# Row decay behind the product of queries and state, squares accumulated on ScalarE, two inversions split between VectorE and GpSimd

## Chip, cores and metric

One Trainium2 chip. The kernel runs on 8 cores; each core computes 256 of the 2048 output tokens and reads 512 tokens (the 256 before its own for the state; cores that hold the first half of a sequence get zeros there). The cores do not talk to each other. The time is the device time in us of the slowest core; of several runs the median is given.

## The reference

```python
xn = layernorm(x)                                  # x: 4 x 512 x 256
qkv = silu(causal_dwconv(xn @ qkv_w.T, conv_w))    # 4 taps
q, k, v = split(qkv)                               # 16 query heads, 4 key/value heads of 128
q = l2norm(q) * 128 ** -0.5;  k = l2norm(k)
alpha = exp(log_sigmoid(xn @ gk_w.T) / 16);  beta = sigmoid(xn @ b_w.T)
for t in tokens:                                   # per head, state S: 128 x 128
    S = S * alpha[t]
    S = S + outer(k[t], (v[t] - k[t] @ S) * beta[t])
    o[t] = q[t] @ S
o = o * rsqrt(mean(o * o) + 1e-5) * out_norm_w * silu(xn @ g_w.T)
s = o @ o_w.T
f = bitlinear(sigmoid(bitlinear(xn, w1)) * bitlinear(xn, w2), w3)   # ternary weights
out = x + s * silu(f)
```

## The kernel before

The recurrence is computed in chunks of 128 tokens. A core goes through 4 groups (n = 0 to 3, one key/value head with its 4 query heads each) of 4 chunks (c = 0 to 3; two before its own tokens, two of its own). Matrices are 128 x 128 in float32; a tile of 512 columns holds the 4 heads.

Per group: projections `P`, convolution (`Ca`, `Cb`, `Cc`: three taps on VectorE = DVE, the first on ScalarE = ACT), SiLU (`H`), gate (`G`), transposed keys and values (`TK`, `TV`), key norms (`SK`: reduce on DVE, power and products on GpSimd = POOL; their square `rk2` lets DVE's Gram columns `GR` run), decays between tokens of a chunk (`E`: product on PE, exponential on ACT), and the blocks of the triangular matrix (`BB`, DVE).

The triangular matrices of a group (16 of 128 x 128) are inverted in 32 x 32 blocks along the diagonal, all at once: the blocks go through DRAM into another layout (`BO`, `BI`), 31 steps of substitution follow (`IV`, two instructions a step, each waiting for the one before; step s works on s // 2 + 1 rows of 31 - s), and the inverses go back through DRAM (`SI`, `PI`). Groups 0 and 3 are inverted on DVE, groups 1 and 2 on POOL. The blocks are then merged to 64 and to 128 (`Lt` on DVE, `Lc`, `Ld`, `Le`, `Lf` on PE with copies on ACT and DVE; `Tc` on POOL copies a turned block).

The recurrence over chunks: `Ra` (PE: keys with state; DVE: right-hand side), `Rb` (PE: inverse with it; ACT: scaled copy), `Rc` (PE: output = queries with state + decayed scores with the solution), `Rd` (PE: update; DVE: decayed state plus update; for chunk 0 a copy on ACT). The queries of `Rc` were multiplied beforehand by the decay from the chunk's start to their token: `QR` spreads the cumulated logarithms over the partitions with a product on PE, ACT takes the exponential into `er`, POOL multiplies `QT` by it. The output is copied to `OB` and squared in its bank by ACT, summed by DVE (`Rs`), and normed: `FN` (DVE, then a power on POOL), `FS` (DVE: times factor and gate), `OT` (PE transposes, ACT copies), `OUT` (PE, into one bank for all groups). `QK` are queries with keys, weighed on DVE; `SQ` the norms of queries. `W` are filler products on PE. `Fsum`, `Fth`, `Ft`, `Fu`, `Fd` are the feed-forward part, `Zlog`, `Zdec`, `Zsplit` the decays.

What every engine does, in which order, is written out by hand in `ORDER`: one list for each of the four engines and for SyncE's DMA queue (SP), with entries stage.group (`Rc3.1`: chunk 3 of group 1). Engines run their lists in order and wait for semaphores. A list `HOME` gives each PE product one of 7 PSUM banks; a product waits until the bank's last tenant is freed.

## Time and profile before

| | us |
|---|---|
| median of 3 runs (239.51 to 241.19) | 240.61 |
| the profiled execution | 239.78 |
| its span on the slowest core, 7 | 237.6 |
| spans of all cores | 231.7 to 237.6 |
| PE, DVE, ACT, POOL busy in the span | 197.9, 174.6, 132.7, 102.3 |

The profile is one execution on the slowest core. The span runs from the first to the last instruction; the execution's own time has 2.2 us more around it. Times in the rows are us from the span's start. Idle time of an engine matters only where the next link of the chain waits for that engine.

### The profile page before, as it was taken

To read this page: it belongs to the slowest core of one execution; us is meant where nothing else is said; L and a number is where in the kernel's file an instruction comes from. 1 tells how busy PE (TensorE), PEld (TensorE's weight loads), DVE (VectorE), ACT (ScalarE), POOL (GpSimd) and SP (SyncE) were. 2 spreads that over 40 slices of the span, in tenths; PEclk is the share of its full clock that TensorE was granted. 3 is DMA by queue.
4 is the path that set the end of the run, shared out by engine and by line. 5 is a ranking of instruction groups with operands and counts; after the bars stand their busy time and mean duration, and the time that the engine had idled before them with its cause. 6 is when DMAs were issued, how large, how long until landed. Compare 5 with 4: busy or idle time off the path is not lost. (4 is left out here: it accounts for less than half of the span.)

```text
span 237.6 us, 4325 instructions; the slowest of 8 cores (231.7 to 237.6 us)
## 1 busy us (share of the span) xinstructions
PE 197.9 (83%) x1439; PEld 141.6 (60%) x1439; DVE 174.6 (73%) x463; ACT 132.7 (56%) x246; POOL 102.3 (43%) x206
## 2 busy tenths in 40 slices
PE   7786997699445899798899996968988889998973
PEld 2334853487323467566586855667655687896662
DVE  4769669897999996985784879889897765435532
ACT  2068698579401458858999811782622775362420
POOL 7646103252005898888888885100002735020200
PEclk9999599799959999999999999999999999999979
DMA  6996005074060472044600037300235000020201
GB/s 123 277 308 229 3 4 132 25 150 125 0 127 7 79 195 88 3 98 89 174 4 4 0 50 172 91 0 3 88 55 126 0 3 1 3 87 1 64 24 44
DMA packets 32641, 18.16 MB, mean 76 GB/s; under 512 B 26924, under 2 KB 28780, under 8 KB 32620
## 3 DMA queue, kind: packets, MB, share of 16 engines
q1 hardware_dynamic: 32620, 17.90, 29.8%
q8 instruction: 11, 0.18, 0.3%
q14 instruction: 10, 0.08, 0.1%
HBM read 15.43 MB, written 2.46 MB: 75 GB/s over the span
## 5 line engine op out<-in xcount | busy, mean ns | idle before, releaser
L993 DVE SCALAR_TENSOR_TENSOR cacc<-bank,cwt,cacc 128x256 f32<-128x256 f32 (+3 forms) x72 | 40.0, 568 | 6.2 <-ACT cacc L818 4.8
L550 PE MATMUL bank<-xnT,wt 128*128 128x259 f32 (+1 forms) x96 | 34.1, 490 | 1.4 <-DMA wt<-in_wa 0.7
L550 PEld LDWEIGHTS bank<-xnT,wt 128*128 128x128 f32 x96 | 18.6, 207 | 10.7 <-issue 6.3
L349 POOL TENSOR_TENSOR blkt<-xall,c 128x126 f32<-128x126 f32 (+22 forms) x31 | 11.2, 360 | 19.7 <-DMA c<-diag 17.7
L627 PE MATMUL bank<-wot,outs 128*128 128x256 f32 x64 | 16.8, 413 | 0.0
L504 POOL COPY T<-T 32x512 f32<-32x512 f32 x4 | 2.4, 600 | 33.2 <-DVE T L1050 33.2
L484 POOL TENSOR_TENSOR fo<-fx,nhalf 128x8 f32<-128x8 f32 x4 | 6.6, 1643 | 22.6 <-DVE fx L1095 22.5
L561 PE MATMUL bank<-wg,xnT 128*128 128x512 f32 x32 | 15.1, 600 | 1.1 <-DVE w L1082 0.7
L818 ACT ACTIVATE cacc<-bank,cwt 128x256 f32<-128x256 f32 (+1 forms) x24 | 12.9, 546 | 4.7 <-PE bank L550 4.0
L771 PE MATMUL bank<-ffn_low 128*128 128x256 bf16 x72 | 9.9, 297 | 5.7 <-DVE raws L1177 5.7
L627 PEld LDWEIGHTS bank<-wot,outs 128*128 128x128 f32 x64 | 12.9, 209 | 2.3 <-issue 0.5
L905 ACT ACTIVATE w<-bank,rk 128x512 f32<-128x512 f32 x8 | 5.5, 685 | 15.1 <-PE bank L703 15.0
L460 POOL TENSOR_TENSOR QT<-QT,er 128x512 f32<-128x512 f32 x8 | 10.1, 1270 | 7.9 <-PE bank L588 7.9
L352 POOL TENSOR_TENSOR xall<-xall,blkt 128x126 f32<-128x126 f32 (+22 forms) x31 | 11.8, 382 | 2.4
L1103 DVE SCALAR_TENSOR_TENSOR outs<-outs,fo,SG 128x128 f32<-128x128 f32 x32 | 9.6, 368 | 4.3 <-POOL fo L484 4.3
L834 ACT ACTIVATE QT<-cacc 128x256 f32<-128x256 f32 x16 | 6.6, 415 | 10.8 <-DVE cacc L993 10.7
L352 POOL TENSOR_TENSOR blkU<-blkU,blkt 128x126 f32<-128x126 f32 (+22 forms) x31 | 11.4, 368 | 2.4
L771 PEld LDWEIGHTS bank<-ffn_low 128*128 128x128 bf16 x72 | 7.4, 106 | 8.2 <-DVE raws L1177 6.0
L349 POOL TENSOR_TENSOR blkt<-blkU,blkB 128x126 f32<-128x126 f32 (+22 forms) x31 | 10.9, 352 | 2.2
L598 PE MATMUL bank<-GX,HX 128*128 128x256 bf16 x32 | 6.4, 303 | 5.3 <-DMA HX<-rows 4.6
L834 ACT ACT_TABLE_LOAD x8 | 10.3, 1283 | 0.2
L561 PEld LDWEIGHTS bank<-wg,xnT 128*128 128x128 f32 x32 | 5.8, 190 | 6.7 <-issue 6.3
(227 smaller groups left out, 526.7 us busy)
## 6 DMA issues: line engine op xcount, KB each, us to landing
wt<-in_wa SPq DMA_DIRECT2D x4, 512.0 KB, 4.3
wg<-in_wgate SPq DMA_DIRECT2D x4, 512.0 KB, 3.6
wot<-in_wo SPq DMA_DIRECT2D x4, 512.0 KB, 4.0
wt<-in_wa SPq DMA_DIRECT2D x4, 256.0 KB, 4.6
diag<-BP SPq DMA_DIRECT2D x16, 64.0 KB, 2.1
blkB<-diag SPq DMA_DIRECT2D x4, 256.0 KB, 3.8
c<-diag SPq DMA_DIRECT2D x4, 256.0 KB, 3.8
U<-tri_d SPq DMA_DIRECT2D x16, 64.0 KB, 2.7
```

The costliest lines, as they stand in the source:

```text
L349: eng.tensor_tensor(t, col, row, ALU.mult).then_inc(sub.sem(n), 1)
L352: eng.tensor_tensor(u, u, t, ALU.subtract).then_inc(sub.sem(n), 1)
L460: pool.tensor_tensor(q, q, er[i][:, :], ALU.mult).then_inc(C["qt"].sem(n), 1)
L484: pool.tensor_tensor(fo[:, :], fx[:, :], nhalf[:, 0:NQ * HG], ALU.pow).then_inc(C["nf"].sem(n), 1)
L550: mm = pe.matmul(bank("P", t, n)[:, 0:SEQ - lo], wt[:, t, kk, :], xnT[:, kk, lo:SEQ], start=(kk == 0), stop=(kk == KD - 1))
L561: mm = pe.matmul(bank("G", i, n)[:, :], xnT[:, kk, c * P:(c + 1) * P], wg[:, kk, :], start=(kk == 0), stop=(kk == KD - 1))
L627: mm = pe.matmul(total[:, i * D:(i + 1) * D], OT[i % 2][:, h * P:(h + 1) * P], wot[:, h, :], start=(n == 0 and i == 0 and h == 0), stop=(n ...
L771: mm = pe.matmul(bank("Fu", m, 0, w)[:, 0:OWN], w12[w][:, kk, m * P:(m + 1) * P], parts[a][:, kk, :], start=(kk == 0 and a == 0), stop=(kk ...
L818: act.activation(cacc[t % 2][:, 0:w - lo], b[:, lo:w], ACT.Identity, scale=cwt[:, n, t, 3:4]).then_inc(C["raw"].sem(n), 1)
L834: act.activation(silu_at(n, t), src, ACT.Silu).then_inc(C["silu"].sem(n), 1)
L993: dve.scalar_tensor_tensor(a, b, cwt[:, n, t, 3 - d:4 - d], a, ALU.mult, ALU.add).then_inc(C["conv"].sem(n), 1)
L1103: last = dve.scalar_tensor_tensor(o, o, fo[:, HG * i + h:HG * i + h + 1], SG[n][:, i * CW + h * P:i * CW + (h + 1) * P], ALU.mult, ALU.mult)
```

## The change

- The row decay leaves the queries. `QR` is gone on PE, ACT and POOL. A new stage `Rq` is the product of plain queries and state, in a bank of its own; ACT copies it to `OB`. `Rc` keeps the scores with the solution alone. DVE (`Rs`) then forms `OB` = `OB` times the decay `eG` (one number a token, so one a partition) plus the bank of `Rc`, one instruction a head; ACT squares `OB` head by head with an accumulator output in place of DVE's reduce. The state's update waits for `Rq` and no longer for `Rc`.
- Inversions of groups 1 and 2: steps 0 to 15 stay on POOL (`IV0` to `IV3`, four steps each), steps 16 to 30 go to DVE. An engine's first step of a group waits until the engine's group before is wholly inverted.
- Small ones: the negated decay has a tile of its own (`nG`), the last decays are read where they are (no copy `dec`), a second sum of key norms (`kq`) is gone.
- All five lists of `ORDER` and `HOME` are new. The core of the diff (of the lists of ACT and DVE the new one alone):

```diff
     pe="""
-        XT0.0 XT1.0 W3.0 Fsum0.0 P0.0 P1.0 P2.0 P3.0 Zlin.0 P4.0 P5.0 Fsum1.0 P0.1 TK.0 Zsum.0 GR.0 P1.1 Zrow.0
-        Fsum2.0 G0.0 G1.0 E0.0 E1.0 QR0.0 TK.1 QR1.0 E2.0 E3.0 W7.0 P2.1 Fu0.0 Fu1.0 E0.1 GR.1 E1.1 Fu2.0 E2.1
-        E3.1 TV.0 P3.1 P4.1 P5.1 W5.0 P0.2 Fu3.0 Fu4.0 Fu5.0 W1.0 SQ0.0 P1.2 Fd0.0 QR0.1 QK0.0 SQ1.0 QK1.0 Fd1.0
-        QK0.1 QR1.1 TK.2 QK1.1 Lc0.0 P2.2 E0.2 E1.2 Ld0.0 GR.2 Le0.0 E2.2 E3.2 SQ0.1 Lf0.0 Rb0.0 G0.1 W4.0 Rd0.0
-        SQ1.1 TV.1 QR0.2 Ra1.0 QR1.2 W2.0 P3.2 Rb1.0 Rd1.0 P4.2 TV.2 Ra2.0 P5.2 P0.3 Rb2.0 E0.3 Lc0.1 E1.3 Rc2.0
-        E2.3 Ld0.1 E3.3 Rd2.0 Le0.1 Ra3.0 P1.3 Rb3.0 P2.3 Lf0.1 P3.3 W0.0 TK.3 Rb0.1 Rc3.0 Rd0.1 GR.3 Ra1.1 G1.1
-        QK0.2 QK1.2 Rb1.1 P4.3 Rd1.1 SQ0.2 Lc0.2 G0.2 Ra2.1 OT0.0 Ld0.2 Rb2.1 OT1.0 Le0.2 P5.3 Rd2.1 Rc2.1 Lf0.2
-        OUT0.0 Rb0.2 G1.2 Rd0.2 TV.3 OUT1.0 Ra3.1 G0.3 Rb3.1 Ra1.2 Rc3.1 QK0.3 Rb1.2 QK1.3 Rd1.2 Lc0.3 QR0.3
-        QR1.3 SQ1.2 Ra2.2 Ld0.3 Rb2.2 Le0.3 Rc2.2 Lf0.3 SQ0.3 Rb0.3 Rd2.2 Rd0.3 OT0.1 OT1.1 Ra1.3 Ra3.2 SQ1.3
-        Rb1.3 Rb3.2 Rd1.3 OUT0.1 Ra2.3 Rc3.2 Rb2.3 OUT1.1 Rc2.3 Rd2.3 OT0.2 Ra3.3 OUT0.2 Rb3.3 OT1.2 W6.0 Rc3.3
-        OUT1.2 G1.3 OT0.3 OT1.3 OUT0.3 OUT1.3""",
+        XT0.0 XT1.0 W0.0 Fsum0.0 P0.0 P1.0 Fsum1.0 P2.0 P3.0 TK.0 Zlin.0 P4.0 W5.0 P5.0 P0.1 GR.0 Zsum.0 G0.0
+        W2.0 Zrow.0 P1.1 G1.0 Fsum2.0 SQ0.0 TK.1 E0.0 E1.0 E2.0 Fu0.0 E3.0 Fu1.0 E0.1 GR.1 E1.1 E2.1 P2.1 Fu2.0
+        QK0.0 Fu3.0 TV.0 Fu4.0 P3.1 SQ1.0 Fu5.0 E3.1 QK1.0 P4.1 P5.1 Fd0.0 Fd1.0 P0.2 W4.0 TV.1 P1.2 P2.2 QK0.1
+        QK1.1 E0.2 TK.2 Lc0.0 SQ0.1 W7.0 E1.2 Ld0.0 GR.2 Le0.0 E2.2 SQ1.1 P3.2 E3.2 Lf0.0 P4.2 Rb0.0 G0.1 Rd0.0
+        P5.2 Ra1.0 P0.3 Rb1.0 P1.3 Rd1.0 TV.2 P2.3 Ra2.0 E0.3 Rq2.0 Rb2.0 Lc0.1 Rd2.0 Rc2.0 Ld0.1 TK.3 Ra3.0
+        Le0.1 E1.3 GR.3 P3.3 E2.3 Rq3.0 Rb3.0 E3.3 Lf0.1 SQ0.2 W1.0 Rb0.1 Rc3.0 P4.3 Rd0.1 QK0.2 TV.3 Ra1.1 G1.1
+        Rb1.1 P5.3 Rd1.1 Lc0.2 Rq2.1 Ra2.1 Ld0.2 OT0.0 G0.2 Le0.2 Rb2.1 OUT0.0 OT1.0 Lf0.2 QK1.2 OUT1.0 Rd2.1
+        Rb0.2 G1.2 Rc2.1 Rd0.2 Ra3.1 Rq3.1 Ra1.2 QK0.3 Rb3.1 Rb1.2 Rc3.1 SQ1.2 Rd1.2 G0.3 Ra2.2 SQ0.3 Lc0.3
+        Rq2.2 Rb2.2 Ld0.3 Rd2.2 Le0.3 Rc2.2 Ra3.2 Lf0.3 Rq3.2 Rb0.3 OT0.1 OT1.1 Rd0.3 Rb3.2 Ra1.3 OUT0.1 Rb1.3
+        Rc3.2 Rd1.3 OUT1.1 Ra2.3 Rq2.3 Rb2.3 OT0.2 SQ1.3 Rd2.3 Rc2.3 W6.0 Ra3.3 QK1.3 OT1.2 Rb3.3 Rq3.3 Rc3.3
+        OUT0.2 OUT1.2 G1.3 W3.0 OT0.3 OT1.3 OUT0.3 OUT1.3""",
...
     act="""
+        XT0.0 Fsum0.0 Fsum1.0 P0.0 P1.0 H0.0 P2.0 H1.0 P3.0 Fsum2.0 H2.0 TK.0 H3.0 Zexp.0 P4.0 P5.0 Zdec0.0 H4.0
+        P0.1 Fsum3.0 H5.0 P1.1 G0.0 G1.0 H0.1 Zdec1.0 E0.0 E1.0 E2.0 Fu0.0 E3.0 TK.1 Fu1.0 E0.1 E1.1 SQ0.0 E2.1
+        P2.1 Fu2.0 Fu3.0 H1.1 TV.0 Fu4.0 Fu5.0 H2.1 E3.1 P3.1 P4.1 Fd0.0 Fd1.0 H3.1 P5.1 H4.1 P0.2 H5.1 P1.2
+        SQ1.0 TV.1 H0.2 P2.2 TK.2 Lc0.0 Lc1.0 H1.2 E0.2 E1.2 Ld0.0 Ld1.0 E2.2 Le0.0 Le1.0 E3.2 SQ0.1 Lf0.0 Lf1.0
+        Rb0.0 P3.2 H2.2 Rd0.0 P4.2 H3.2 P5.2 SQ1.1 Rb1.0 H4.2 P0.3 H5.2 G0.1 P1.3 Rb2.0 TV.2 Lc0.1 Lc1.1 H0.3
+        Rq2.0 H1.3 P2.3 Ld0.1 Ld1.1 TK.3 E0.3 P3.3 Le0.1 Le1.1 E1.3 Rb3.0 Rq3.0 E2.3 E3.3 Lf0.1 Rb0.1 Rc2.0
+        Rc3.0 Rd0.1 H2.3 SQ0.2 P4.3 Rb1.1 G1.1 H3.3 P5.3 Lf1.1 Lc0.2 Lc1.2 OT0.0 TV.3 Ld0.2 Ld1.2 G0.2 Le0.2
+        Rq2.1 Rb2.1 Le1.2 OT1.0 Lf0.2 Lf1.2 H4.3 Rb0.2 G1.2 Rd0.2 H5.3 Rq3.1 Rb3.1 Rb1.2 Rc2.1 SQ1.2 G0.3 Rc3.1
+        Lc0.3 Lc1.3 Rb2.2 SQ0.3 Ld0.3 Ld1.3 Le0.3 Le1.3 Lf0.3 Rb0.3 OT0.1 OT1.1 Rd0.3 Rq2.2 Rq3.2 Lf1.3 Rb3.2
+        Rb1.3 Rc2.2 Rc3.2 Rb2.3 SQ1.3 Rq2.3 OT0.2 Rb3.3 Rq3.3 OT1.2 Rc2.3 Rc3.3 G1.3 OT0.3 OT1.3""",
...
     dve="""
+        XT1.0 Fth0.0 Ft0.0 Ca0.0 Cb0.0 Cc0.0 Fth1.0 Ca1.0 Cb1.0 Cc1.0 Ca2.0 Cb2.0 Cc2.0 Ca3.0 Cb3.0 Cc3.0
+        Zlog0.0 Ft1.0 Zlog1.0 Ca4.0 Cb4.0 Cc4.0 Ca5.0 SK.0 Cb5.0 Zdec0.0 Cc5.0 Zsplit.0 Ca0.1 GR.0 Cb0.1 Fth2.0
+        Cc0.1 Ft2.0 BB0.0 BB1.0 BB2.0 BB3.0 SK.1 Fu0.0 Ca1.1 Fu1.0 Cb1.1 GR.1 Cc1.1 Ca2.1 BB0.1 BB1.1 BB2.1
+        Cb2.1 Fu2.0 Cc2.1 IV0.0 Fu3.0 IV1.0 IV2.0 IV3.0 IV4.0 IV5.0 Fu4.0 IV6.0 IV7.0 IV8.0 IV9.0 IV10.0 IV11.0
+        Fu5.0 IV12.0 IV13.0 BB3.1 IV14.0 IV15.0 Ca3.1 IV16.0 IV17.0 IV18.0 IV19.0 IV20.0 IV21.0 IV22.0 IV23.0
+        IV24.0 IV25.0 IV26.0 IV27.0 IV28.0 IV29.0 Cb3.1 IV30.0 Cc3.1 Ca4.1 Cb4.1 QK0.0 Cc4.1 Ca5.1 SQ0.0 Cb5.1
+        Cc5.1 Ca0.2 Cb0.2 QK1.0 Cc0.2 Ca1.2 Lt.0 Cb1.2 QK0.1 QK1.1 Cc1.2 SQ1.0 SK.2 IV16.1 Ld0.0 Ld1.0 IV17.1
+        IV18.1 GR.2 IV19.1 BB0.2 BB1.2 IV20.1 BB2.2 BB3.2 IV21.1 Ca2.2 IV22.1 Cb2.2 IV23.1 Cc2.2 IV24.1 Ca3.2
+        IV25.1 IV26.1 Cb3.2 IV27.1 IV28.1 IV29.1 Cc3.2 IV30.1 Ra1.0 Ca4.2 Cb4.2 Cc4.2 Ca5.2 SQ0.1 Cb5.2 SQ1.1
+        Cc5.2 Rd1.0 Ca0.3 Cb0.3 Ra2.0 Lt.1 Cc0.3 Ca1.3 Cb1.3 Cc1.3 Rd2.0 Rs2.0 Ld0.1 Ld1.1 IV16.2 IV17.2 IV18.2
+        IV19.2 IV20.2 SK.3 IV21.2 Ra3.0 IV22.2 Ca2.3 IV23.2 Cb2.3 IV24.2 IV25.2 IV26.2 IV27.2 IV28.2 IV29.2
+        Cc2.3 IV30.2 GR.3 Rs3.0 BB0.3 BB1.3 BB2.3 BB3.3 FN.0 Ca3.3 Ra1.1 Cb3.3 Cc3.3 Ca4.3 Lt.2 Cb4.3 Rd1.1
+        FS0.0 FS1.0 IV0.3 Cc4.3 IV1.3 Ra2.1 IV2.3 Ld0.2 Ld1.2 IV3.3 IV4.3 IV5.3 IV6.3 IV7.3 IV8.3 IV9.3 IV10.3
+        Ca5.3 IV11.3 IV12.3 IV13.3 IV14.3 IV15.3 IV16.3 IV17.3 IV18.3 IV19.3 IV20.3 IV21.3 IV22.3 Cb5.3 IV23.3
+        IV24.3 Rd2.1 IV25.3 IV26.3 Cc5.3 IV27.3 IV28.3 IV29.3 IV30.3 Ra3.1 Ra1.2 Rs2.1 QK0.2 SQ0.2 QK1.2 Rs3.1
+        Rd1.2 Lt.3 Ra2.2 FN.1 Ld0.3 Ld1.3 SQ1.2 Rd2.2 FS0.1 SQ0.3 QK0.3 Ra3.2 FS1.1 Ra1.3 Rs2.2 Rs3.2 Rd1.3 FN.2
+        Ra2.3 FS0.2 FS1.2 Rd2.3 Ra3.3 Rs2.3 QK1.3 Rs3.3 SQ1.3 FN.3 FS0.3 FS1.3 END.0""",
...
     pool="""
-        Zx0.0 Zx1.0 Zx2.0 Zc.0 Zx3.0 Zx4.0 SK.0 Rk0.0 SK.1 Rk1.0 IV0.1 IV1.1 IV2.1 QR0.0 QR1.0 IV3.1 Tc.0 IV4.1
-        SK.2 IV5.1 IV6.1 QR0.1 QR1.1 IV7.1 Rk0.1 IV0.2 Rk2.0 IV1.2 IV2.2 Tc.1 IV3.2 IV4.2 IV5.2 IV6.2 IV7.2 SK.3
-        Rk0.2 Rk1.1 FN.0 Tc.2 Rk2.1 Rk1.2 Tc.3 QR0.2 QR1.2 Rk2.2 FN.1 Rk0.3 QR0.3 Rk1.3 Rk2.3 QR1.3 FN.2 FN.3""",
+        Zx0.0 Zx1.0 Zx2.0 Zx3.0 Zx4.0 Zc.0 SK.0 SK.1 Rk0.0 Rk1.0 IV0.1 IV1.1 IV2.1 Tc.0 IV3.1 SK.2 Rk0.1 IV0.2
+        IV1.2 Rk2.0 IV2.2 IV3.2 Tc.1 SK.3 FN.0 Rk1.1 Rk0.2 Tc.2 Rk2.1 Rk1.2 Tc.3 Rk2.2 FN.1 Rk0.3 Rk1.3 Rk2.3
+        FN.2 FN.3""",
...
     sp="""
-        Wk.1 Wk.2 Zst.0 Wq.1 Rows.0 Rows.1 Wg.1 BO.0 EY.1 BI.0 BO.1 BI.1 SI.0 Wo.0 PI.0 Wq.2 Rows.2 EY.2 Wk.3
-        BO.2 BI.2 SI.1 PI.1 Rows.3 EY.3 Wq.3 SI.2 PI.2 Wg.2 BO.3 BI.3 Wg.3 SI.3 PI.3 Wo.1 Wo.2 Wo.3""")
+        Wk.1 Zst.0 Wq.1 Rows.0 Rows.1 Wo.0 BO.0 BI.0 EY.1 Wq.2 BO.1 Rows.2 Wk.2 BI.1 SI.0 PI.0 Wg.1 Wk.3 EY.2
+        BO.2 BI.2 Rows.3 Wq.3 SI.1 PI.1 EY.3 SI.2 PI.2 BO.3 BI.3 Wg.2 SI.3 Wg.3 PI.3 Wo.1 Wo.2 Wo.3""")
...
-    QR=("eq", lambda j: j + 1), OT=("ot", lambda j: j + 1), Lc=("xe32", lambda j: 2), Ld=("uc", lambda j: 2),
+    Rq=("ob", lambda j: j - NS + 1), OT=("ot", lambda j: j + 1), Lc=("xe32", lambda j: 2), Ld=("uc", lambda j: 2),
...
-    Rc=("sr", lambda j: j - NS + 1), Rd=("s", lambda j: j + 1), XT=("xte", lambda j: KD), Zlin=("zc", lambda j: 1),
...
+    Rc=("oe", lambda j: j - NS + 1), Rd=("s", lambda j: j + 1), XT=("xte", lambda j: KD), Zlin=("zc", lambda j: 1),
...
-        def inverted_before(engine):
-
-            groups = list(dict.fromkeys(n for name, _, n in program(engine) if name == "IV"))
-            return dict(zip(groups[1:], groups))
+        def inverted_before(engine, steps):
+
+            parts = [(n, steps[j][0]) for name, j, n in program(engine) if name == "IV"]
+            first = {n: s for n, s in reversed(parts)}
+            groups = list(dict.fromkeys(n for n, _ in parts))
+            return {(n, first[n]): m for n, m in zip(groups[1:], groups)}
 
         def invert_blocks(eng, n, p, steps, scratch, before):
 
             sub = C["sub"]
-            if steps[0] == 0 and n in before:
-                wait(eng, sub, before[n], 2 * STEPS)
+            if (n, steps[0]) in before:
+                wait(eng, sub, before[n, steps[0]], 2 * STEPS)
             if steps[0] == 0:
...
-                def q_decay(n, p, i):
-                    wait(pool, C["eq"], n, i + 1)
-                    wait(pool, C["qkp"], n, i + 1)
-                    wait(pool, C["sqp"], n, i + 1)
-                    q = QT[n % 3][:, i * CW:(i + 1) * CW]
-                    pool.tensor_tensor(q, q, er[i][:, :], ALU.mult).then_inc(C["qt"].sem(n), 1)
...
+                def rq(n, p, c):
+                    i = c - NS
+                    wait(pe, C["s"], n, c)
+                    wait(pe, C["silu"], n, 6)
+                    wait_bank(pe, "Rq", c, n)
+                    for h in range(HG):
+                        mm = pe.matmul(bank("Rq", c, n)[:, h * P:(h + 1) * P], heads(QT[n % 3], i)[:, h, :], S[p][:, h * P:(h + 1) * P],
+                                       start=True, stop=True)
+                    mm.then_inc(C["oq"].sem(n), 1)
+
                 def rc(n, p, c):
-                    i = c - NS
                     wait(pe, C["ye"], n, c + 1)
-                    wait(pe, C["pt"], n, i + 1)
-                    wait(pe, C["qt"], n, i + 1)
+                    wait(pe, C["pt"], n, c - NS + 1)
                     wait_bank(pe, "Rc", c, n)
-                    b = bank("Rc", c, n)
                     for h in range(HG):
-                        pe.matmul(b[:, h * P:(h + 1) * P], heads(QT[n % 3], i)[:, h, :], S[p][:, h * P:(h + 1) * P],
-                                  start=True, stop=False)
-                        mm = pe.matmul(b[:, h * P:(h + 1) * P], heads(decays_at(n, c))[:, h, :], RY[p][:, h * P:(h + 1) * P],
-                                       start=False, stop=True)
+                        mm = pe.matmul(bank("Rc", c, n)[:, h * P:(h + 1) * P], heads(decays_at(n, c))[:, h, :], RY[p][:, h * P:(h + 1) * P],
+                                       start=True, stop=True)
                     mm.then_inc(C["o"].sem(n), 1)
 
                 def rd(n, p, c):
@@ -802,8 +795,8 @@
...
-                def row_decay(n, p, i):
-                    wait(act, C["qrp"], n, i + 1)
-                    wait(act, C["qt"], n - 1, i + 1)
-                    act.activation(er[i][:, :], bank("QR", i, n)[:, :], ACT.Exp).then_inc(C["eq"].sem(n), 1)
...
-                def rc(n, p, c):
+                def rq(n, p, c):
                     i = c - NS
-                    wait(act, C["o"], n, i + 1)
+                    wait(act, C["oq"], n, i + 1)
                     wait(act, C["otp"], n - 1, i + 1)
                     if n == 0:
                         act.wait_ge(f_q, 4)
-                    act.copy(OB[:, i * CW:(i + 1) * CW], bank("Rc", c, n)[:, :]).then_inc(C["oe"].sem(n), 1)
-                    act.activation(bank("Rc", c, n)[:, :], bank("Rc", c, n)[:, :], ACT.Square).then_inc(C["o2"].sem(n), 1)
+                    act.copy(OB[:, i * CW:(i + 1) * CW], bank("Rq", c, n)[:, :]).then_inc(C["ob"].sem(n), 1)
+
+                def rc(n, p, c):
+                    i = c - NS
+                    wait(act, C["oe"], n, i + 1)
+                    wait(act, C["sr"], n if i else n - 1, i or NQ)
+                    for h in range(HG):
+                        last = act.activation(sq[:, h * P:(h + 1) * P], OB[:, i * CW + h * P:i * CW + (h + 1) * P], ACT.Square,
+                                              accum_out=so[p][:, HG * i + h:HG * i + h + 1])
+                    last.then_inc(C["sr"].sem(n), 1)
...
+                        act.mul(nG[:, :], eG[:, :], -1.0).then_inc(s_eg, 1)
...
                 def rd(n, p, c):
                     wait(dve, C["su"], n, c + 1)
-                    wait(dve, C["o"], n, max(0, c - NS + 1))
+                    wait(dve, C["oq"], n, max(0, c - NS + 1))
                     wait(dve, C["s"], n, c)
+                    if n == 0:
+                        dve.wait_ge(s_eg, 2)
                     for h in range(HG):
-                        j = HG * c + h
+                        j = n * UNITS + HG * c + h
                         s = S[p][:, h * P:(h + 1) * P]
-                        last = dve.scalar_tensor_tensor(s, s, dec[n][:, j:j + 1], bank("Rd", c, n)[:, h * P:(h + 1) * P],
+                        last = dve.scalar_tensor_tensor(s, s, eGC[:, j:j + 1], bank("Rd", c, n)[:, h * P:(h + 1) * P],
                                                         ALU.mult, ALU.add)
                     last.then_inc(C["s"].sem(n), 1)
 
                 def rs(n, p, c):
                     i = c - NS
-                    wait(dve, C["o2"], n, i + 1)
-                    dve.tensor_reduce(so[p][:, HG * i:HG * (i + 1)], heads(bank("Rc", c, n)), AX.X, ALU.add).then_inc(C["sr"].sem(n), 1)
+                    wait(dve, C["ob"], n, i + 1)
+                    wait(dve, C["o"], n, i + 1)
+                    if n == 0:
+                        dve.wait_ge(s_eg, 1)
+                    for h in range(HG):
+                        j = n * UNITS + HG * c + h
+                        o = OB[:, i * CW + h * P:i * CW + (h + 1) * P]
+                        last = dve.scalar_tensor_tensor(o, o, eG[:, j:j + 1], bank("Rc", c, n)[:, h * P:(h + 1) * P], ALU.mult, ALU.add)
+                    last.then_inc(C["oe"].sem(n), 1)
 
                 def out_factor(n, p, _):
                     wait(dve, C["sr"], n, NQ)
```

## Rows read from the trace of the kernel before

**Rows 1.** The page, busy time of each engine (share of span, instructions).

```profile
PE 197.9 (83%) x1439; PEld 141.6 (60%) x1439; DVE 174.6 (73%) x463; ACT 132.7 (56%) x246; POOL 102.3 (43%) x206
```

**Rows 2.** Windows: length, busy PE, PEld, DVE, ACT, POOL, granted clock, DMA share, GB/s.

```profile
58.20:153.05 94.85, 78.05 (x664) 54.60 (x663) 77.35 (x201) 58.12 (x116) 63.70 (x152) 0.96 0.32 74
...
153.05:173.00 19.95, 17.44 (x149) 13.78 (x149) 17.76 (x69) 10.69 (x23) 0.00 (x0) 1.00 0.09 27
173.00:183.05 10.05, 8.39 (x48) 5.51 (x46) 8.21 (x19) 3.06 (x6) 0.70 (x2) 1.00 0.54 107
183.05:225.45 42.40, 39.82 (x350) 32.63 (x350) 23.43 (x69) 22.45 (x40) 13.89 (x11) 1.00 0.07 20
...
228.20:233.55 5.35, 5.31 (x18) 4.05 (x16) 0.00 (x0) 0.69 (x1) 0.00 (x0) 0.68 0.00 0
```

**Rows 3.** POOL's timeline, inversions: start, length, engine, line, operation, idle time before.

```profile
72.80 0.24 POOL L349 TENSOR_TENSOR blkt<-xall,c 128x31 f32<-128x31 f32 x1 [17.70 <-DMA c<-diag]
...
88.71 0.46 POOL L352 TENSOR_TENSOR xall<-xall,blkt 128x128 f32<-128x128 f32 x1
...
107.98 0.23 POOL L352 TENSOR_TENSOR xall<-xall,blkt 128x16 f32<-128x16 f32 x1
...
137.36 0.23 POOL L352 TENSOR_TENSOR blkU<-blkU,blkt 128x16 f32<-128x16 f32 x1
...
139.10 0.20 POOL L472 TENSOR_TENSOR rk<-rk 128x4 f32<-128x4 f32 x1
```

**Rows 4.** DVE's timeline: waits of the start, group 0, blocks, group 3.

```profile
25.33 0.29 DVE L1122 COPY softplus<-bank 128x128 f32<-128x128 f32 x1 [1.51 <-PE bank L738]
...
30.97 0.29 DVE L1130 SCALAR_TENSOR_TENSOR softplus<-softplus 128x128 f32<-128x128 f32 x1 [1.58 <-ACT softplus L940]
...
47.39 0.43 DVE L1038 TENSOR_TENSOR BP<-PTown,gr 128x256 f32<-128x256 f32 x1 [0.98 <-ACT PTown L866]
...
58.23 0.19 DVE L349 TENSOR_TENSOR blkt<-blkU,blkB 128x31 f32<-128x31 f32 x1 [1.17 <-DMA blkB<-diag]
...
98.65 0.62 DVE L1038 TENSOR_TENSOR BP<-raws,gr 128x256 f32<-128x256 f32 x1
...
143.40 0.41 DVE L1038 TENSOR_TENSOR BP<-ffn_low,gr 128x256 f32<-128x256 f32 x1
...
163.39 0.30 DVE L349 TENSOR_TENSOR blkt<-xall,c 128x135 f32<-128x135 f32 x1
...
172.78 0.18 DVE L352 TENSOR_TENSOR xall<-xall,blkt 128x16 f32<-128x16 f32 x1
```

**Rows 5.** Timeline of the last stage, PE and DVE.

```profile
198.56 1.10 PE L691 MATMUL bank<-w,ffn_low 128*128 128x512 f32 x2
...
219.66 0.46 PE L714 MATMUL bank<-w,QT 128*128 128x128 f32 x2
...
225.47 2.19 DVE L1103 SCALAR_TENSOR_TENSOR outs<-outs,fo,SG 128x128 f32<-128x128 f32 x8 [1.75 <-POOL fo L484]
```

**Rows 6.** Groups: line, operation, shapes, count | busy us, mean ns | idle before.

```profile
L1089 DVE TENSOR_REDUCE so<-bank 128x4 f32<-128x512 f32 x8 | 5.5, 687 | 4.1 <-ACT bank L921 4.1
...
L1082 DVE SCALAR_TENSOR_TENSOR S<-S,dec,bank 128x128 f32<-128x128 f32 x16 | 4.5, 343 | 3.6 <-PE bank L726 3.6
...
L460 POOL TENSOR_TENSOR QT<-QT,er 128x512 f32<-128x512 f32 x8 | 10.1, 1270 | 7.9 <-PE bank L588 7.9
...
L871 ACT ACT_TABLE_LOAD x2 | 2.6, 1283 | 0.0
...
L856 ACT ACTIVATE Vn<-bank,ik 128x128 f32<-128x128 f32 x12 | 3.4, 367 | 0.0
...
L968 ACT ACTIVATION_READ_ACCUMULATOR BP<-raws 128x1 f32 x2 | 0.4, 190 | 0.0
...
L871 ACT ACTIVATE er<-bank 128x512 f32<-128x512 f32 x8 | 4.6, 599 | 1.3 <-POOL QT L460 1.3
```

**Rows 7.** The chain that ended last: start us, us, what.

```profile
204.10 1.73 PE bank L627 x8
```

87 lines of the change are left out of this document (27 added, 60 removed).

## The prediction

> **What bounds the kernel now.** I read the busy row first [rows 1]: no engine is full, PE 83%, DVE 73%, POOL 43% of the span. So I cut the span at the events that hand it on [rows 2]. From 58.2 to 153.05 PE, DVE and POOL are each busy for 64 to 78 of 95 us. The timelines of POOL and DVE tell who sets the pace [rows 3, 4]. DVE inverts group 0 from 58.23, POOL group 1 from 72.80 to 108.2 and group 2 right behind it to 137.6. Only then does POOL reach the key norms of group 3 (their square at 139.10), and DVE's Gram columns, the blocks, the DMA round trip and group 3's inversion follow, 153.07 to 172.97. POOL's queue sets the middle. From there a second stage runs: inverses out and in by DMA, PE's first product of the merge at about 183.05, then 42.4 us with PE busy for 39.8 [rows 2], until the last gated product starts at 225.47 [rows 5], then the output.
>
> The profiled execution took 239.78 us, its span 237.6; the median of the runs is 240.61, 0.83 above it. I sum on the span and add 3.0 at the end. About 1%, 2.4 us, is what a measurement of this kernel can tell from no change.
>
> **Start.** In the new order the ternary step of the second weight stands between the two log steps. DVE waited there 1.51 and 1.58 us [rows 4], and part of both is filled: I take 1.3 us. The row sums of decays no longer stand between PE's second and third exponent, for which DVE waited 0.98 us at 47.39 [rows 4]. Group 0's blocks are thus built some 2 us earlier. Its inversion waited for their round trip by 1.17 us [rows 4], so it starts at 56.2 instead of 58.23. DVE's work in between is the same and just covers that. Bounds: gain of 0 to 3 us; I take 2.0.
>
> **The inversions.** One inversion is 31 steps of two instructions, each waiting for the last. On POOL steps 0 to 15 took 72.80 to 89.17 less 2.5 us of query decays between them, 13.9 us; the rest to 108.2 less 5.5 of other work, 13.5 us; group 2 is alike [rows 3]. On DVE the last 15 steps of group 3 took 163.39 to 172.97 less 1.1 us for a state, 8.5 us [rows 4]. The split gives no overlap inside a group, and POOL's first step of group 2 waits for DVE's last of group 1. So POOL loses 27 us and DVE gets 2 x 8.5 = 17.0.
>
> Between the first step of group 0 and the first of group 3, DVE was busy 77.3 of 94.85 us [rows 2]. Added: 17.0 for the halves; 0.9 for the outputs of group 0 (four instructions like the state update's in place of one reduce: 343 ns each, but one begins some 0.28 us behind the other, as the gated products do [rows 5, 6]; 4 x 0.28 - 0.69 = 0.43 each); 1.0 for two convolution taps moved in. Moved out: 3.0 (two query-key weightings, one right-hand side, a feed-forward step). The blocks of group 2 took 0.62 us an instruction beside POOL's inversion, those of group 3 took 0.41 with POOL elsewhere [rows 4]; eight of them now fall where POOL waits for DVE's half, less 1.4. Sum 77.3 + 17.0 + 0.9 + 1.0 - 3.0 - 1.4 = 91.8. Following the new queue hand-over by hand-over, with these durations, I find 1.8 us of waiting left where 17.5 was: the inversion's steps and the taps now stand where DVE waited for PE and ACT. That is 93.6, against 94.85. Group 3's inversion starts 2.0 + 1.3 = 3.3 us earlier. The waiting left is the unknown: 0 to 17.5 us. The nearest rows are the last inversion itself, 19.95 us with 17.8 busy and no wait but short gaps [rows 2], so I take the low end.
>
> The Trainium skill, "SBUF — State Buffer", section "Who interferes with whom", makes the port pair shared by VectorE and GpSimd an exclusive lock that an instruction with two SBUF inputs contends for. The 0.62 against 0.41 agrees; were it chance instead, the sum would be 1.4 us later.
>
> **Group 3's inversion** takes in four taps (1.7 us) and a right-hand side (1.0) that stood elsewhere: 22.6 us for 19.95. Of 3.3 us gained 0.6 is left. SP's queue puts a 512 KB weight load between the inverses' store and their return, so I let 0.4 go: PE's merge starts at 182.8, 0.2 us earlier. The moved taps are no loss by themselves; they leave DVE freer behind, where two weightings moved in take their place.
>
> **The last stage.** Off it go: a table load of 1.28 and two exponentials of 0.6 on ACT [rows 6] that stood between the merge's first and second copies, and POOL's 1.27 us multiplications of queries [rows 6]. Part was covered by PE's wait for a right-hand side; the first product of group 3's recurrence comes 1.5 us sooner behind the merge's start (15.5 us before, 198.56 [rows 5] less 183.05). From there to the last attention product took 21.1 us, 198.56 to 219.66 [rows 5]. Its links are PE product 0.95, DVE 1.1, PE 0.95, ACT 0.7, PE 0.95, DVE 1.1, and PE put other work between: three output products of 1.73 [rows 7] and two attention products of about that length, half of each the part of the queries with the state. Now that part is a group of its own, laid where PE waits for DVE or ACT, and the output products of group 2 stand behind the last attention product. Adding up PE's new queue with these durations gives 17.9 us: 3.2 less.
>
> Against it: the end of group 3. Before, from 219.66 to the gated product 5.8 us [rows 5]: product, copy, square, reduce, power on POOL. Now: product 0.9, four DVE instructions 1.05, squares on ACT, power. Two chunks of four squares of 128 columns stand back to back on ACT. None with an accumulator of this width is in the trace. The nearest rows: 128 columns in 0.37 (spaced 0.28) and a read of the accumulator in 0.19 [rows 6]. Bounds 4 x 0.38 and 4 x 0.56, 1.5 to 2.2 us a chunk; I take 1.9. That makes 7.15 us, 1.35 more. If ACT's copies were not covered by PE's three products behind it, 1 us more would be due.
>
> Behind the gated product I change nothing: 8.1 us to the end. Sum: -0.2 - 1.5 - 3.2 + 1.35 = -3.6 us. The span comes to 234.0, the execution to 236.2, the median to **237.0 us**.
>
> ACT sees 13 switches of function table instead of 18, counted in the order lists: 5 x 1.28 = 6.4 us [rows 6]; nothing but the one above lies on the path. The Trainium skill, "ScalarE: Activation LUTs", section "What ACT_TABLE_LOAD costs", adds a drain of about 1.38 us to each. The row shows no idle time ahead of the loads, so the trace does not agree; with it, the switch removed from the last stage would be worth up to 1.4 us more.
>
> **The rivals.** (a) DVE becomes a queue that is full and late. From 56 to 172 it has next to no slack, and it hands work to POOL and takes it back four times. POOL's copy of the turned block waits for DVE and stands ahead of the last quarter of its half; I found 1.1 us of slack there in group 1 and 1.6 in group 2. If 8 of the 17.5 us of waiting remain instead of 1.8, everything moves by 6.2: 243.2 us, slower. It ends ahead of before from 5.4 us of waiting down. For it: the waits were on chains through PE and ACT, which the change does not shorten there. Against: they are scattered over many short hand-overs, and there is work of DVE's own ahead of each now.
>
> (b) The split does not speed the middle: the steps stay a strict sequence, and the start gains nothing. Then 2.0 us are missing: 239.0, no change that can be told. The same comes out if the squares take their upper bound and the recurrence gains half.
>
> (c) PE's clock. The last output products ran at a granted clock of 0.68 of 2.4 GHz, partly at the lower level of 1.2, behind a stretch in which PE waited for the gated products, and 16 matmuls took 5.3 us [rows 2] where 8 took 1.73 [rows 7]. The new order puts filler products there. If the clock stays at 2.4 GHz, 1.8 us more are saved: 235.2.
>
> **How the numbers follow.** Forecast 0.45, (a) 0.15, (b) 0.28, (c) 0.12. Faster by over 1% holds the forecast and (c), 0.57; within 1% is (b), 0.28; slower is (a), 0.15. For the range I go from (c) with the lower bound of the squares and the full 3 us at the start, 235.2 - 0.8 - 1.0 = 233.4, to the part of (a) with 6.5 us of waiting, 241.7; this leaves out some 0.2.
>
> **What would show it.** Group 0's first step at 56; POOL's queue done with its half of group 2 by 123; group 3's first step at 150, its last ending at 172.4; DVE busy over 95% in between; merge at 182.8; last attention product at 215; gated product at 222; ACT's squares near 0.47 us a head. I am wrong if DVE shows more than 5 us of waits between the two inversions, or if a product of the recurrence is late for another reason, above all an ACT queue that stands at the squares.

## The result and the profile after

The changed kernel takes 237.37 us (median of 4 runs, 236.89 to 237.83) beside 240.90 for the kernel before (4 runs, 239.51 to 241.50): ratio 0.986, 95% interval 0.981 to 0.991. The profiled execution took 236.89 us; its slowest core is core 3 with a span of 234.7. In some executions one die or both run at a lower granted clock (0.80 to 0.87 instead of 0.92 and more) and the time is 2 to 4% longer; such executions, and the cores of such a die, are left out below, so that some experiments have no ratio and are read from the cores that remain.

The page of the changed kernel, busy time of each engine; before is [rows 1]:

```profile
PE 195.1 (83%) x1431; PEld 139.3 (59%) x1431; DVE 185.0 (79%) x547; ACT 128.7 (55%) x289; POOL 67.9 (29%) x129
```

POOL lost 34 us, DVE gained 10. The windows, cut at or within 0.3 us of the events of [rows 2], the last one from the gated product on (length, busy PE, PEld, DVE, ACT, POOL, granted clock, DMA share, GB/s):

```profile
59.66:154.04 94.38, 76.64 (x646) 54.55 (x646) 86.03 (x262) 55.61 (x122) 36.48 (x84) 0.98 0.34 77
154.04:176.00 21.96, 18.89 (x150) 13.82 (x150) 19.97 (x76) 10.87 (x23) 0.00 (x0) 1.00 0.00 1
...
185.50:224.00 38.50, 37.94 (x340) 31.47 (x335) 22.54 (x78) 20.52 (x63) 8.57 (x7) 1.00 0.07 17
224.00:231.50 7.50, 5.75 (x28) 3.96 (x26) 3.08 (x10) 1.97 (x3) 0.00 (x0) 1.00 0.18 63
```

Between the first steps of the inversions of groups 0 and 3 (the first window) DVE is now busy for 86.0 us, POOL for 36.5; the last stage is shorter; and the clock of the last products is 1.00 where it was 0.68. DVE's timeline of core 3 has the waits that remain at the start, and the first and last step of group 3; before is [rows 4]:

```profile
44.63 0.43 DVE L1035 TENSOR_TENSOR BP<-PTpre,gr 128x256 f32<-128x256 f32 x1 [1.34 <-ACT PTpre L859]
...
48.47 0.42 DVE L1035 TENSOR_TENSOR BP<-PTown,gr 128x256 f32<-128x256 f32 x1 [1.74 <-ACT PTown L859]
...
59.66 0.19 DVE L353 TENSOR_TENSOR blkt<-blkU,blkB 128x31 f32<-128x31 f32 x1 [2.04 <-DMA blkB<-diag]
...
154.04 0.19 DVE L353 TENSOR_TENSOR blkt<-xall,c 128x31 f32<-128x31 f32 x1 [1.51 <-issue]
...
175.80 0.19 DVE L356 TENSOR_TENSOR xall<-xall,blkt 128x16 f32<-128x16 f32 x1
```

Group 0's inversion starts later than before, not earlier: the blocks wait twice for ACT's exponentials, and the inversion 2.04 us for the blocks' return from DRAM. POOL's timeline, first steps of its two halves; before is [rows 3]:

```profile
78.33 0.24 POOL L353 TENSOR_TENSOR blkt<-xall,c 128x31 f32<-128x31 f32 x1 [24.18 <-DMA c<-diag]
...
111.54 0.24 POOL L353 TENSOR_TENSOR blkt<-blkU,blkB 128x31 f32<-128x31 f32 x1 [14.03 <-issue]
```

POOL waits 24 us for group 1's blocks. Of the 14 us the first 12 are for DVE's half of group 1, which ends at 109.33; the last 2 are for group 2's own blocks, which land from DRAM at 111.42. POOL is no longer what sets the middle. PE's and DVE's timelines of the last stage; before is [rows 5]:

```profile
199.83 1.10 PE L679 MATMUL bank<-w,ffn_low 128*128 128x512 f32 x2
...
218.28 1.13 PE L709 MATMUL bank<-w,ffn_low 128*128 128x128 f32 x8
219.25 3.62 PE L615 MATMUL bank<-wot,outs 128*128 128x256 f32 x16
```

```profile
222.07 0.17 DVE L1101 SCALAR_TENSOR_TENSOR fx<-so,eq 128x8 f32<-128x8 f32 x1 [0.63 <-ACT sq L916]
223.99 1.14 DVE L1109 SCALAR_TENSOR_TENSOR outs<-outs,fo,SG 128x128 f32<-128x128 f32 x4 [1.75 <-POOL fo L478]
225.32 1.14 DVE L1109 SCALAR_TENSOR_TENSOR outs<-outs,fo,SG 128x128 f32<-128x128 f32 x4 [0.19 <-ACT SG L831]
```

From group 3's first recurrence product to its attention product 18.45 us (21.1 before), from there to the gated product 5.7.

The eight cores of one execution differ by 4 to 8 us at group 3's first step, but most stretches between two instructions repeat more closely. So here and below a stretch is taken on every core, as the difference of two starts in that core's timelines, and the median over the cores stands. Between runs with the same lists there the stretches behind the merge repeat within 0.4 us; the one between the two first steps was 92.4 to 93.9. The 92.6 of the table is at the low end of this, and the kernel before has one profile; its gain there is 1.6 to 3.1 us.

| stretch (median of 8 cores, us) | before | after | forecast change | change |
|---|---|---|---|---|
| start of the span to group 0's first step | 56.6 | 57.6 | -2.0 | +1.0 |
| there to group 3's first step | 95.5 | 92.6 | -1.3 | -2.9 |
| group 3's inversion | 19.9 | 21.95 | +2.65 | +2.05 |
| its end to the merge's first transposition | 7.5 | 7.4 | +0.4 | -0.1 |
| to the first recurrence product of group 3 | 17.0 | 16.1 | -1.5 | -0.9 |
| to its last attention product | 21.1 | 18.45 | -3.2 | -2.65 |
| to the gated product | 5.8 | 5.7 | +1.35 | -0.1 |
| to the end of the last output product | 6.4 (8.1 on 3 cores) | 6.67 | 0 | +0.3 (-1.4) |

### The profile page after: what moved, and what is told of

It is laid out like the page before. It is cut to its first block, busy times and chain, and to the rows that moved or that the text cites. A ratio compares the mean times of both kernels' runs of the same rounds, so it can differ in the third digit from the quotient of the medians.

```text
span 234.3 us, 4357 instructions; the slowest of 8 cores (229.3 to 234.7 us)
## 1 busy us (share of the span) xinstructions
PE 195.1 (83%) x1431; PEld 139.3 (59%) x1431; DVE 185.0 (79%) x547; ACT 128.7 (55%) x289; POOL 67.9 (29%) x129
## 4 chain that ended last, share of the span: by engine, by line
DVE 39%; PE 28%; DMA 17%; issue 6%; SPq 5%; ACT 3%; POOL 0%; DVEq 0%; ACTq 0%; POOLq 0%
DVE blkt L353 9%; DVE cacc L990 6%; DVE blkU L356 5%; PE bank L615 4%; DVE xall L356 4%; PE bank L691 3%; DMA U<-tri_d 3%; DMA tri_d<-blkU 3%; PE bank L719 3%; DMA tri_d<-xall 3%; PE bank L709 3%; PE bank L679 2%; DMA diag<-BP 2%; DMA blkB<-diag 2%; SPq L432 2%
## 5 line engine op out<-in xcount | busy, mean ns | idle before, releaser
L615 PE MATMUL bank<-wot,outs 128*128 128x256 f32 x64 | 14.8, 379 | 0.0
L353 DVE TENSOR_TENSOR blkt<-blkU,blkB 128x126 f32<-128x126 f32 (+22 forms) x46 | 11.6, 252 | 3.1 <-DMA blkB<-diag 1.9
L353 DVE TENSOR_TENSOR blkt<-xall,c 128x126 f32<-128x126 f32 (+22 forms) x46 | 11.7, 254 | 2.6 <-issue 1.6
L353 POOL TENSOR_TENSOR blkt<-xall,c 128x126 f32<-128x126 f32 (+14 forms) x16 | 5.6, 353 | 26.9 <-DMA c<-diag 25.8
L356 DVE TENSOR_TENSOR blkU<-blkU,blkt 128x126 f32<-128x126 f32 (+22 forms) x46 | 11.7, 255 | 1.6
L356 DVE TENSOR_TENSOR xall<-xall,blkt 128x126 f32<-128x126 f32 (+22 forms) x46 | 11.7, 254 | 1.6
L1068 DVE SCALAR_TENSOR_TENSOR w<-bank,nG,Vn 128x128 f32<-128x128 f32 x24 | 6.7, 343 | 6.4 <-PE bank L679 6.4
L1094 DVE SCALAR_TENSOR_TENSOR outs<-outs,eG,bank 128x128 f32<-128x128 f32 x32 | 8.9, 341 | 3.1 <-PE bank L709 3.1
L893 ACT ACTIVATE RY<-bank,rk 128x512 f32<-128x512 f32 x8 | 5.5, 688 | 9.7 <-PE bank L691 9.7
L353 POOL TENSOR_TENSOR blkt<-blkU,blkB 128x126 f32<-128x126 f32 (+14 forms) x16 | 5.6, 353 | 15.5 <-issue 14.4
```

Of the source, the lines that this page charges most:

```text
L353: eng.tensor_tensor(t, col, row, ALU.mult).then_inc(sub.sem(n), 1)
L356: eng.tensor_tensor(u, u, t, ALU.subtract).then_inc(sub.sem(n), 1)
L615: mm = pe.matmul(total[:, i * D:(i + 1) * D], OT[i % 2][:, h * P:(h + 1) * P], wot[:, h, :], start=(n == 0 and i == 0 and h == 0), stop=(n ...
L893: act.activation(RY[p][:, :], bank("Rb", c, n)[:, :], ACT.Identity, scale=rk[n][:, c:c + 1]).then_inc(C["ye"].sem(n), 1)
L1094: last = dve.scalar_tensor_tensor(o, o, eG[:, j:j + 1], bank("Rc", c, n)[:, h * P:(h + 1) * P], ALU.mult, ALU.add)
```

## Experiments

**Was it the split?** All of groups 1 and 2 back on POOL.

```diff
 dve
-  IV16.1 to IV30.1, IV16.2 to IV30.2
 pool
-  IV3.1 SK.2 Rk0.1              IV3.2 Tc.1 SK.3
+  IV3.1 SK.2 IV4.1 IV5.1 IV6.1 IV7.1 Rk0.1
+  IV3.2 Tc.1 IV4.2 IV5.2 IV6.2 IV7.2 SK.3
```

> The changed kernel with the split undone: steps 16 to 30 of groups 1 and 2 back on POOL, all else as in the changed kernel. Theory: the split only exchanges two engines that are equally late. POOL starts group 1 at 78.3 us in the changed kernel; two whole inversions of 27.4 us and some 3 us of other work bring POOL to the key norms of group 3 at about 137.5 and DVE's Gram columns to about 139, where they stand now (139.0), while DVE gets 15 us of waits. Time 236.5 to 238.5 us, the changed kernel's 237.4 within 1%. Rival, the prediction's own step: the split is what speeds the middle, and without it group 3's inversion starts 3 us later: 240 us or more.

Measured: ratio to the kernel before 0.994 (0.988 to 0.999); its runs took 238.9 to 240.0 us, between what my theory and the rival forecast. The stretch between the two first steps is 96.4 us (92.4 to 93.9 with the split), and group 3's inversion starts at 153.9 us instead of 151.0, as the rival said. DVE's timeline of this kernel (core 1), its longest wait in the middle:

```profile
141.04 1.13 DVE L1000 SCALAR_TENSOR_TENSOR gr<-bank,rk,cs 128x128 f32<-128x128 f32 x4 [7.13 <-POOL rk L466]
```

DVE waits 7.1 us for POOL's key norms. My theory had counted 3 us of other work on POOL, which is 5.2, and none of POOL's own waits, 2.1 us on this core. The prediction's step stands: without the split POOL sets the pace.

**Why the start was lost.** First edit: ACT's fourth exponential ahead of the feed-forward product and its tanh.

```diff
 pe, act
-  E2.0 Fu0.0 E3.0
+  E2.0 E3.0 Fu0.0
```

> The changed kernel with one stage moved on two lists: the fourth decay exponent of group 0 ahead of the first feed-forward product, on PE and on ACT. Theory: group 0's blocks are late because ACT's fourth exponential stands behind a tanh that waits 1.84 us for 12 feed-forward products; DVE then builds the four blocks without a wait, the build takes 3.2 us instead of a median of 4.3 over the cores, and everything behind moves by 1.0 to 1.5 us: 236.0 us. Rival: the blocks go out on a queue that is busy anyway, or DVE, full until the last inversion, loses the gain again: 237.4 us.

Measured: one execution, 232.98 us, too few for an interval. So I read the stretches of the profiled execution, those behind the first step on cores 0, 1, 4 and 5. Building the blocks takes 2.77 us instead of 4.31, the first block to the first step 12.1 instead of 14.6, everything behind is unchanged (92.8 between the two first steps, 38.4 from the merge's transposition to the output factor). ACT's timeline of this kernel (core 4) has the four exponentials in a row, the tanh (L948) behind them:

```profile
42.00 1.08 ACT L856 ACTIVATE PTpre<-bank 128x512 f32<-128x512 f32 x2 [1.03 <-PE bank L588]
42.98 1.09 ACT L856 ACTIVATE PTown<-bank 128x512 f32<-128x512 f32 x2
45.20 0.38 ACT L948 ACTIVATE raws<-bank 128x256 f32<-128x256 f32 x1 [1.14 <-PE bank L761]
```

So about 2.5 us of the lost start hang on this one place in two lists.

Second edit: three transfers away from the blocks' round trips.

```diff
 sp
-  Wo.0 BO.0 BI.0 EY.1 Wq.2      Wk.3 EY.2 BO.2
+  BO.0 EY.1 BI.0 Wq.2           Wk.3 EY.2 Wo.0 BO.2
                 def gate_weights(n, p, _):
+                    if n == 2:
+                        wait(sp, C["dgr"], 3, 2)
```

> The changed kernel with three transfers moved away from the round trips of the blocks: the identity blocks of group 1 stand between the store and the return of group 0's blocks (as in the kernel before) instead of behind the return, the first output weights are loaded 35 us later, and the gate weights of group 2 are held until group 3's blocks have landed. Theory: these transfers share the DMA engines with the blocks; the return of group 0's blocks takes a median of 4.7 us instead of 5.5 and that of group 3's 4.5 instead of 6.0, as in the kernel before; group 3's inversion starts 2.2 us earlier and the time is 235.2 us. Rival: the held gate weights come too late for PE, which runs its list in order, and group 1's recurrence waits by as much as was gained: 237.4 us.

There is no execution left whose time can be compared; the stretches ahead of the tail are read all the same. From the built blocks to the issue of their return 3.56 us instead of 4.78, and as much on cores 0 to 5 of the next run: the output weights ahead of the store had cost 1.2. The first block to the first step takes 12.6 us instead of 14.6. Group 3's inversion no longer waits for its blocks (1.3 to 2.3 us in the changed kernel), but this does not hold in the next run, where it waits 0.6 to 1.3 us. DVE's timeline of this kernel, core 2:

```profile
148.28 2.18 DVE L1108 SCALAR_TENSOR_TENSOR outs<-outs,fo,SG 128x128 f32<-128x128 f32 x8
150.38 0.18 DVE L350 TENSOR_TENSOR blkt<-xall,c 128x31 f32<-128x31 f32 x1
```

And yet the stretch between the two first steps is 93.1 us, as without the edit.

Both edits together:

> The changed kernel with both edits, the exponent's place and the three transfers. Theory: the two gains lie one behind the other on the path through group 0's blocks and add up: 3.2 to 3.7 us, 234 us. Rival: DVE's list or the Pool's start of group 1 takes the place, and no more than the better of the two alone is left: 235.2 us.

Again there is none whose time can be compared; on cores 0 to 5 the first block to the first step takes 12.3 us, no less than with the exponent alone, and that between the two first steps 92.9. The gains do not add: in this run and in that of the exponent DVE starts group 0's inversion on every core without a wait (1.7 to 2.8 us in the changed kernel), so its own list ahead of the first step is the limit.

**What made the recurrence shorter?** Two edits of PE's list in group 3.

```diff
 pe, first run
-  Ra3.3 QK1.3 OT1.2 Rb3.3 Rq3.3 Rc3.3 OUT0.2 OUT1.2
+  Ra3.3 OUT0.2 QK1.3 OT1.2 Rb3.3 Rq3.3 Rc3.3 OUT1.2
 pe, second run
-  Ra2.3 Rq2.3 Rb2.3 OT0.2 SQ1.3 Rd2.3 Rc2.3
+  Ra2.3 Rb2.3 OT0.2 SQ1.3 Rq2.3 Rc2.3 Rd2.3
```

> The changed kernel with one product moved on PE's list: the first output product of group 2 stands between the last keys-with-state product of group 3 and the product with its inverse, where the kernel before had it, and no longer behind the last attention product. Theory: of the 2.65 us by which the changed kernel's recurrence of group 3 is shorter, 1.4 to 1.7 us are this one product's place (1.73 us of PE's time) and only the rest is the decay taken off the queries; the stretch from the merge's first transposition to the last output factor (38.4 us) becomes 39.8 to 40.1, the stretch from the gated product to the end gives 0.3 back, and the time is 238.5 us. Rival: PE waits for DVE's right-hand side there anyway and hides the product: 237.4 us, and the whole gain is the decay's.

> The changed kernel with PE's list changed in group 3 alone: the product of plain queries and state of the first own chunk stands directly ahead of the attention product, as the two halves stood in the kernel before, and the state's update behind both, in place of the query product in PE's wait for the right-hand side. One profile, read by the stretch from the merge's first transposition to the last output factor (38.33 us, the same within 0.06 on every undisturbed run so far). Theory: this freedom of place is what the separate product is worth; PE then waits about 1 us for DVE's right-hand side with nothing to do, and the update comes 1 us later: the stretch takes 39.3 to 40.3 us. Rival: PE is full in this stage anyway, so the product's 1 us is only paid at another place: 38.3 to 38.6 us.

Measured, first run: ratio to before 0.997 (0.987 to 1.007), first recurrence product to last attention product 19.93 us instead of 18.45. Second run (one execution, 239.88 us): 20.05. PE's timeline of the second (core 3) has the two waits, 0.42 us and none in the changed kernel:

```profile
206.26 1.13 PE L688 MATMUL bank<-w,U 128*128 128x128 f32 x8 [1.31 <-DVE w L1065]
...
212.31 1.10 PE L676 MATMUL bank<-w,ffn_low 128*128 128x512 f32 x2 [0.88 <-DVE w L1078]
```

Each edit costs about 1.5 us. The second one puts both the query product and the attention product ahead of the update, the order of the kernel before, so its 1.6 us are for both. The output product's place does not need the decay taken off the queries. Whether the query product's needs it is not shown: no run left the decay on and moved the query half of the old product by itself.

**What the squares cost.** One square of 512 columns and DVE's reduce, as before the change.

```diff
-                    for h in range(HG):
-                        last = act.activation(sq[:, h * P:(h + 1) * P], OB[...], ACT.Square, accum_out=so[p][...])
+                    act.activation(sq[i][:, :], OB[:, i * CW:(i + 1) * CW], ACT.Square).then_inc(C["o2"].sem(n), 1)
 dve
-  FN.n      Rs3.3 SQ1.3 FN.3
+  Rr2.n Rr3.n FN.n (n < 3)      Rr2.3 Rs3.3 SQ1.3 Rr3.3 FN.3
```

> The changed kernel with the squares of the output norm summed in the former way: ACT squares a chunk in one instruction of 512 columns into a tile, DVE reduces it (two more instructions of 0.69 us for each group on DVE), in place of four squares with accumulator. Theory: the accumulator costs nothing at the end of group 3: its four squares take 1.2 us, the one square and the reduce 1.3; from the last attention product to the gated product 5.7 to 5.9 us as now (5.7); but DVE, full up to the last inversion, has 1.4 us more for group 0, and so group 3's inversion starts 1 to 1.4 us later; time 238.5 us. Rival, the prediction's term: accumulating squares cost 0.5 us a chunk more than this, and the end of group 3 is 0.5 to 1 us shorter here: 237 us.

Measured: 238.59 and 239.29 us; merge's transposition to output factor 40.7 us instead of 38.3. Half of that, 1.1 us behind the last attention product, is my placing: the reduce of the first chunk stands ahead of the second chunk's combination, and DVE waits there for the square (timeline, core 3):

```profile
217.41 0.69 DVE L1095 TENSOR_REDUCE so<-sq 128x4 f32<-128x512 f32 x1 [2.24 <-ACT sq L913]
218.02 1.11 DVE L1089 SCALAR_TENSOR_TENSOR outs<-outs,eG,bank 128x128 f32<-128x128 f32 x4
```

The other half, 1.2 us from the transposition to the last attention product, I put down to the reduces of groups 1 and 2, which DVE's list now has there; no run took them apart. Of the middle the theory was wrong: 92.4 us between the two first steps, no longer than without. The disputed size is read from the changed kernel itself, ACT's groups there:

```profile
L916 ACT ACTIVATE sq<-outs 128x128 f32<-128x128 f32 x32 | 9.4, 298 | 0.9 <-DVE outs L1094 0.8
...
L916 ACT ACTIVATION_READ_ACCUMULATOR sq<-outs 128x1 f32 x32 | 6.1, 189 | 0.0
```

and its timeline, where the next square starts 0.30 us behind the one before, the read included:

```profile
220.77 0.31 ACT L916 ACTIVATE sq<-outs 128x128 f32<-128x128 f32 x1
220.98 0.19 ACT L916 ACTIVATION_READ_ACCUMULATOR sq<-outs 128x1 f32 x1
221.07 0.29 ACT L916 ACTIVATE sq<-outs 128x128 f32<-128x128 f32 x1
```

A chunk takes 1.3 us from its first square to its last read, and the first chunk's are done (220.67) before the second's begin.

**The clock.** The two fillers of the end left out.

```diff
 pe
-  Rc2.3 W6.0 Ra3.3      G1.3 W3.0 OT0.3
+  Rc2.3 Ra3.3           G1.3 OT0.3
```

> The changed kernel without the two filler products of the end (0.59 us of PE's time each, one in the recurrence of group 3, one ahead of the last transposition). Theory: PE's clock holds in the last output products because the output products of group 2 now stand behind the last attention product and leave PE only short gaps; the fillers add nothing, the clock stays at full speed on all cores, and the last stretch (6.67 us from the gated product to the end) is the same: 237.0 to 237.4 us. Rival: it is the fillers that hold the clock; without them some cores show the lower level in the last products, as three of eight did in the kernel before, their last stretch is 8.1 us instead of 6.67, and the time is up to 1.5 us longer.

Measured: ratio to before 0.981 (0.970 to 0.992), 6.67 us to the end of the last output product on all cores. The fillers at these two places do nothing for it. PE's timeline of this kernel (core 6), and of the run with the output product between (core 2), around the last products:

```profile
226.09 0.63 PE L603 MATMUL bank<-cs,outs 128*128 128x128 f32 x4 [0.78 <-ACT SG L828]
227.24 0.66 PE L603 MATMUL bank<-cs,outs 128*128 128x128 f32 x4 [0.53 <-DVE outs L1106]
227.74 3.62 PE L612 MATMUL bank<-wot,outs 128*128 128x256 f32 x16
```

```profile
225.52 0.66 PE L603 MATMUL bank<-cs,outs 128*128 128x128 f32 x4 [1.42 <-DVE outs L1106]
226.57 0.66 PE L603 MATMUL bank<-cs,outs 128*128 128x128 f32 x4 [0.40 <-DVE outs L1106]
227.07 5.31 PE L612 MATMUL bank<-wot,outs 128*128 128x256 f32 x16
```

Where PE stood idle 1.3 to 1.5 us ahead of these transpositions (kernel before, the run with the output product between, the run with the reduces) the last 16 products took 4.9 to 5.3 us instead of 3.6 on 3, 3 and 2 of the 8 cores; where it was idle for 0.35 or 0.78 us (changed kernel, run without fillers), on none. Which cores it hits is not shown. What shortens that gap in the changed kernel are the output products of group 2, now both behind the last attention product.

**Is DVE or the chain between DVE and POOL the bound of the middle?** With the exponent's edit: hand-over at step 20; group 1's blocks early; both.

```diff
 step 20
 dve  -  IV16 to IV19 of groups 1 and 2
 pool -  SK.2 Rk0.1          Tc.1 SK.3
      +  SK.2 IV4.1 Rk0.1    Tc.1 IV4.2 SK.3
 early blocks
 pe, act  -  E2.1 P2.1       +  E2.1 E3.1 P2.1
 dve      -  BB2.1 Cb2.1     +  BB2.1 BB3.1 Cb2.1
 sp       -  Wq.2 BO.1 Rows.2 Wk.2 BI.1      +  BO.1 Rows.2 Wk.2 BI.1 Wq.2
```

> The changed kernel with the fourth exponent ahead of the feed-forward product, as in the run of that edit alone, and with the inversions of groups 1 and 2 handed over at step 20 instead of 16: four steps of each go back to POOL. Theory: DVE is the bound from group 0's inversion to group 3's (in the run of the exponent alone it waits less than 1 us there), POOL is busy 39% of that stretch; DVE loses 8 steps of 0.55 us, 4.4 us, POOL gets 8 of 0.85, and 2 to 3.5 us of the 4.4 are won: from the end of group 0's inversion to the first step of group 3's 70.5 us instead of 73.4; time 232 to 233 us. Rival: the groups come back from POOL later than DVE can use them, and DVE waits for POOL at the hand-over by what it was freed of: 235.5 us, as with the exponent alone.

> The changed kernel with the fourth exponent of group 0 ahead of the feed-forward product (as in the run of that edit alone), and group 1's blocks built early: its fourth exponent behind the third on PE and ACT, its last block on DVE behind the other three and ahead of group 0's inversion, SP's load of group 2's query weights behind the blocks' return. POOL's half of group 1 then starts at about 65 us instead of 74. Theory: DVE is the bound of the middle, not the chain that goes between POOL and DVE; its list and its work are the same, so from the end of group 0's inversion to the first step of group 3's the time stays within 1 us of that run, and the kernel is at 233 to 235 us. Rival: the chain is the bound, as the hand-over waits at step 20 suggest, and what POOL is early comes through: 3 us or more less in that stretch, 231 us.

> The same early blocks of group 1, and the hand-over at step 20 instead of 16. Theory: with POOL 9 us earlier the hand-over of group 1 no longer waits, DVE loses 4.4 us of steps, and only the hand-over of group 2 (3.4 us of waiting in the run of step 20 without the early blocks) takes some back: the stretch between the inversions of groups 0 and 3 is 1 to 2.5 us shorter than with the early blocks alone. Rival: group 2's inversion on POOL cannot start before DVE has finished group 1's, so the slower steps of POOL lengthen that chain as before and DVE waits for it: 1 us or more longer than with the early blocks alone.

Measured: step 20, profiled execution 236.75 us, 94.3 us between the two first steps (92.8 with the exponent's edit alone): nothing won of 4.4. DVE's timeline (core 3) shows where it went, at the two hand-overs:

```profile
96.11 1.04 DVE L351 TENSOR_TENSOR blkt<-xall,c 128x121 f32<-128x121 f32 x1 [1.41 <-POOL xall L354]
...
126.50 0.29 DVE L351 TENSOR_TENSOR blkt<-blkU,blkB 128x121 f32<-128x121 f32 x1 [3.44 <-POOL blkU L354]
```

The rival held: what DVE was freed of, it waits for POOL.

Early blocks: no time can be compared, but cores 4 and 5 can be read. POOL starts group 1 at 61.6 us (core 4), and from the end of group 0's inversion to group 3's first step it is 73.2 us, as without (73.2). But the early start never reached the hand-over, so this run does not test my theory. In POOL's list the copy of group 0's turned block (`Tc.0`) stands ahead of the last quarter of its half, and POOL's timeline (core 4) has it waiting for DVE's transposition:

```profile
83.51 0.60 POOL L496 COPY T<-T 32x512 f32<-32x512 f32 x1 [11.65 <-DVE T L1045]
```

POOL's half of group 1 ends at 88.1 us, where it ended without early blocks too (87.8, core 4 of the exponent's run). Group 0's inversion itself now takes 21.3 us, as in the kernel before, instead of 19.6.

Early blocks and step 20: 73.2 and 76.6 on these two cores, again nothing won. The same copy holds POOL up, and DVE waits 1.4 and 0.4 us at the hand-over of group 1, 4.2 and 3.9 at that of group 2. There POOL cannot begin early at all: its first step waits for DVE's last step of group 1 and for group 2's blocks, and comes 1.3 to 2.6 us behind that step (both runs of step 20).

So with the hand-over at step 16 DVE is the bound, which its own timeline shows: with the exponent's edit, on core 4, the only waits above 0.2 us between the two first steps are one of 0.25 us and one of 1.8 us for group 3's blocks; none is for POOL. At step 20 the chain between DVE and POOL is. Whether an earlier hand-over of group 1 would win anything with the copy out of the way is open.

**A version from these findings**: the exponent's edit, and PE's gate product of group 3 ahead of the output products of group 2.

```diff
 pe
-  Rc3.3 OUT0.2 OUT1.2 G1.3 W3.0
+  Rc3.3 G1.3 OUT0.2 OUT1.2 W3.0
```

> What the runs so far point to: the changed kernel with the fourth exponent of group 0 ahead of the feed-forward product, and PE's gate product of group 3 ahead of the two output products of group 2 instead of behind them. Theory: the first edit brings the blocks' build to 2.8 us (4.3 in the changed kernel) and the first inversion some 2 us forward, as in its own run; the second takes away the 0.3 us for which the second gated product waits for its gate (the stretch from the gated product to the end 6.40 us instead of 6.67). 2 to 2.8 us in all: 234.6 to 235.4 us against the changed kernel's 237.4, and clearly ahead of the kernel before. Rival: the gaps of PE in front of the last output products grow when the gate product no longer stands in them, the granted clock falls there on some cores as in the kernel before, and 1.4 us of the gain are lost: 236 to 237 us.

It failed: 0.997 (0.993 to 1.001) of the kernel before. The start is as forecast (2.77 us to build the blocks, 12.1 from the first block to the first step), but from the gated product to the end of the last output product it takes 11.6 us in the median instead of 6.67. PE's timeline, core 2, one of three cores with 9.9 us:

```profile
222.14 1.96 PE L551 MATMUL bank<-wg,xnT 128*128 128x512 f32 x4 [1.98 <-DVE qn L1006]
223.93 3.62 PE L612 MATMUL bank<-wot,outs 128*128 128x256 f32 x16
...
230.88 3.69 PE L612 MATMUL bank<-wot,outs 128*128 128x256 f32 x16 [2.03 <-DMA wot<-in_wo]
```

The gate product waits for its bank, whose tenant DVE frees 2 us later, and holds the output products up behind it; group 3's output weights are loaded into the place of group 2's only when these are done, and the last products wait 2 us for them. On the other five the clock fell as well, 11.6 to 11.8 us. That was my rival, the two waits were not. The exponent's edit alone remains the best that I ran, by its stretches; its time rests on one execution.

## Why the prediction came out right, and which steps did not

The forecast was 237.0 us for 237.37, but that it came so close is in part luck: the start missed by 3.0 us, and the middle (1.6 better), the end of group 3 (1.45) and, on the cores where it had fallen, the clock (1.4) made up for it and for smaller gains in the recurrence. The changes of the table sum to -3.3 us, -5.0 on those cores, for -3.6. On the profiled core the times named as signs came 2 to 4 us late, from the first step of group 0 (59.7 for 56) to the gated product (224.0 for 222).

- **Start: failed.** The forecast that it "starts at 56.2 instead of 58.23" became 57.6 for 56.6 in the median, 59.66 on the profiled core: a term of -2.0 was +1.0. The first block is indeed begun 1.6 us earlier (43.2 for 44.8). But I followed the row sums that left PE's exponents and did not see that the new list puts the feed-forward product in the same place: ACT's fourth exponential waits for it (2.5 us by the first of the two edits). On the queue I priced group 3's weight load and not the output weights ahead of group 0's store, 1.2 us.
- **Middle: right in kind, mis-sized.** -2.9 us for -1.3 by these profiles, which makes up for the start; the split is worth 2.5 to 4 us here by the run without it. DVE became the bound, as said. Rival (a) did not come: on the profiled core 3.7 us of waits longer than 0.2 us remain between the two first steps, 1.8 to 6.8 on the eight cores, above the 5 us of the sign on core 1 alone. But DVE is 91% busy, not over 95%: 86.0 us busy and 8.4 of gaps and waits for 91.8 and 1.8. I had counted the gaps between their steps as busy time of the halves (1.3 us: they are busy for 15.7, not 17.0), group 0's inversion is busy for 1.3 less, and instructions that stand directly behind each other overlap in the trace by 10.6 us in sum instead of 7.8.
- A gain that I did not have: group 0's inversion takes 19.6 us instead of 21.3, since POOL now begins only about when it ends (78.3 and 79.3 on core 3; 72.8 and 79.4 before). The run with the early blocks bears this out: POOL begins early again, and it takes 21.3. Its 62 instructions on DVE sum to 15.8 us alone (changed kernel, core 3) and to 18.0 with POOL's steps beside it for half of the time (early blocks, core 4). I had used contention only for group 2's blocks, 0.42 us an instruction now as forecast. The Trainium skill, "SBUF — State Buffer", "Who interferes with whom", says that the port pair which VectorE shares with GpSimd is held by one of them at a time; these numbers agree.
- **Group 3's inversion**: 21.95 us for 22.6. The weight load between the inverses' store and their return delays the return's issue by 0.3 us in the median, as thought, but the return is quicker; behind the inversion the merge starts no earlier and no later.
- **Recurrence: right in kind, somewhat smaller.** -0.9 and -2.65 us for -1.5 and -3.2; two places behind the second are shown by the two runs. What the first is made of (table load, exponentials, POOL's products) no run took apart.
- **End of group 3: wrong size.** +1.35 became -0.1. The squares take 1.3 us a chunk, below my lower bound of 1.5, because the accumulator's read runs beside the next square; and the two chunks do not queue.
- **Clock: rival (c) came true**, worth up to 1.7 us on those cores where it had fallen, the profiled one among them; 0.3 goes back because the gate product comes later, so 1.4 is left. Its ground was wrong: with the fillers out the clock held, and with one output product moved away it fell on three cores, fillers and all.
- Table loads: 14 instead of 19, five fewer as counted, 1.28 us each, with 0.2 us of idle time in all ahead of the five at SiLU. The Trainium skill, "ScalarE: Activation LUTs", "What ACT_TABLE_LOAD costs", adds a drain of about 1.38 us to each switch; this trace, too, does not show it.
- Rival (b) was priced too low: by the prediction's own terms a start and a middle without gain lack 2.0 + 1.3 = 3.3 us, which gives 240.3 us and not 239.0.

## What to carry to other kernels

A reordered list is read stage by stage for what stands directly ahead of every link of the path, on each engine and on the DMA queue: one tanh ahead of one exponential cost 2.5 us of a change that gained 3.5. Work split between two engines helps until one is full or a hand-over waits, and the profile tells which by the fuller engine's waits. Starting one engine earlier wins nothing while an entry further down its list still waits for the other: one copy held POOL up for 12 us here. Before a product is pulled ahead, look at who frees its bank and which load waits for the products that it pushes back.

## What the runs showed that I had not expected

- A square of 128 columns with an accumulator takes 0.30 us and its read 0.19, but the next square starts 0.29 to 0.30 us behind the one before, while the read still runs.
- DVE's inversion steps took 15.8 us alone, and 18.0 where POOL ran the same kind of steps for half of the time.
- The cores of one execution reach group 3's inversion between 148.7 and 154.0 us (changed kernel), with the same instructions and most of the same stretches; the slowest core, which is the time, is another one from run to run.
